# Expert weights loaded in the routing stage, and row products placed ahead of expert products, in a two-layer network

### What does this kernel compute?

```python
# layer 0, 2048 tokens of 256: 64 experts, 6 per token, capacity 48
h = silu(einsum('ech,ehf->ecf', buf, w_gate)) * einsum('ech,ehf->ecf', buf, w_up)
out = einsum('ecf,efh->ech', h, w_down)
# layer 1: 32 experts, 4 per token, every weight a product of low-rank factors
rg = xf @ Rg.T
ru = xf @ Ru.T
g = silu(rg @ Ug_e.T @ Cg_e.T)
u = ru @ Uu_e.T @ Cu_e.T
y += w_e[:, None] * (((g * u) @ Rd.T) @ Ud_e.T @ Cd_e.T)
```

### What was edited?

The weight buffers of the first layer's experts and their semaphores are made outside the stages. The routing stage's queue loads groups 0 and 1 behind the shared expert's weights; in the expert stage the queue loads rows 0, metadata, rows 1, and from group 2 on rows and weights as before. In the last layer's preparation all eight turns and all sixteen row products stand between experts 0 and 1, and the rest of the side work comes three experts earlier.

```diff
+class ExpertWeights:
+    def __init__(self, nc, ctx):
+        sb, _, sem = buffers(nc, ctx)
+        self.gate = [sb(f"e_wg{h}", [P, 4 * KC, F0]) for h in range(2)]
+        self.up = [sb(f"e_wu{h}", [P, 4 * KC, F0]) for h in range(2)]
+        self.down = [sb(f"e_wd{h}", [F0, 4, D]) for h in range(2)]
+        self.ready = [sem(f"e_w_in{h}") for h in range(2)]
+    def load(self, eng, t, n):
+        h = n % 2
+        for dst, w in ((self.gate, "L0_ffn_w_gate"), (self.up, "L0_ffn_w_up")):
+            eng.dma_start(dst[h][:, :, :], t[w][n * 4:(n + 1) * 4].rearrange("e (c p) f -> p (e c) f", p=P)
+                          ).then_inc(self.ready[h], 16)
+        eng.dma_start(self.down[h][:, :, :], t["L0_ffn_w_down"][n * 4:(n + 1) * 4].rearrange("e f d -> f e d")
+                      ).then_inc(self.ready[h], 16)
...
@@ moe0_route, sync
                 sp.dma_start(wsd[:, :], t["L0_ffn_ws_down"]).then_inc(shared_in, 16)
+                for n in range(2):
+                    weights.load(sp, t, n)
                 sp.wait_ge(shared_in, 48)
...
@@ moe0_experts, sync, load(n, h)
-                    for dst, w in ((wg, "L0_ffn_w_gate"), (wu, "L0_ffn_w_up")):
-                        sp.dma_start(dst[h][:, :, :], ...).then_inc(w_in[h], 16)
-                    sp.dma_start(wd[h][:, :, :], ...).then_inc(w_in[h], 16)
...
                     load(n, n % 2)
+                    weights.load(sp, t, n)
...
@@ prepare, tensor
                 gate_turn()
+                for j in range(2, 8):
+                    turn(j)
+                for tile in range(NT):
+                    reduce_x(tile)
                 expert(1)
-                turn(2)
-                turn(3)
-                for tile in range(4):
-                    reduce_x(tile)
-                expert(2)
-                for j in range(4, 8):
-                    turn(j)
-                for tile in range(4, 8):
-                    reduce_x(tile)
-                expert(3)
-                for tile in range(8, 16):
-                    reduce_x(tile)
-                expert(4)
                 shared_turn(0)
                 shared_turn(1)
-                expert(5)
+                expert(2)
                 shared_up(0)
                 shared_up(1)
+                expert(3)
+                shared_p()
+                expert(4)
+                rank()
+                expert(5)
+                place()
                 expert(6)
-                shared_p()
-                expert(7)
-                rank()
-                expert(8)
-                place()
-                expert(9)
                 pe.wait_ge(slot_kept, 2)
...
```

More of the change, by code:

```diff
@@ L694, with moe0_route @@
 SLOTS_AT, WEIGHTS_AT, ID_AT = D, D + 8, D + 16
-def moe0_route(nc, core, t, base, xbuf):
+def moe0_route(nc, core, t, base, xbuf, weights):
     with ExitStack() as ctx:
@@ L908, in _, with moe0_experts @@
                 pool.wait_ge(sent, 16 * NT * K0)
-def moe0_experts(nc, core, t, xbuf, ybuf):
+def moe0_experts(nc, core, t, xbuf, ybuf, weights):
     with ExitStack() as ctx:
@@ L917, in moe0_experts @@
         H = range(2)
-        wg = [sb(f"e_wg{h}", [P, U * KC, F0]) for h in H]
-        wu = [sb(f"e_wu{h}", [P, U * KC, F0]) for h in H]
-        wd = [sb(f"e_wd{h}", [F0, U, D]) for h in H]
+        wg, wu, wd, w_in = weights.gate, weights.up, weights.down, weights.ready
         xg = [sb(f"e_xg{h}", [2 * CAP, 2, D]) for h in H]
@@ L931, in moe0_experts @@
         o_ps = [ps(f"e_ops{r}", [P, 512]) for r in range(2)]
-        w_in = [sem(f"e_w_in{h}") for h in H]
         x_in = [sem(f"e_x_in{h}") for h in H]
@@ L1176, in moe0 @@
         base = sb("m0_base", [P, NT, D])
-        stage(nc, moe0_route, core, t, base, xbuf)
-        stage(nc, moe0_experts, core, t, xbuf, ybuf)
+        first = ExpertWeights(nc, ctx)
+        stage(nc, moe0_route, core, t, base, xbuf, first)
+        stage(nc, moe0_experts, core, t, xbuf, ybuf, first)
         stage(nc, moe0_combine, core, base, ybuf)
@@ L2195 @@
 W_BUFS = 3
-SIDE = [("turn", 0), ("turn", 1), ("down", 0), ("gate", 0), ("turn", 2), ("turn", 3), *[("reduce", tile) for tile in range(4)],
-        *[("turn", j) for j in range(4, 8)], *[("reduce", tile) for tile in range(4, 16)],
+SIDE = [("turn", 0), ("turn", 1), ("down", 0), ("gate", 0), *[("turn", j) for j in range(2, 8)],
+        *[("reduce", tile) for tile in range(NT)],
         ("s_turn", 0), ("s_turn", 1), ("s_up", 0), ("s_up", 1), ("s_p", 0),
@@ L2454, in _ @@
                 gate_turn()
+                for j in range(2, 8):
+                    turn(j)
+                for tile in range(NT):
+                    reduce_x(tile)
                 expert(1)
-                turn(2)
-                turn(3)
-                for tile in range(4):
-                    reduce_x(tile)
-                expert(2)
-                for j in range(4, 8):
-                    turn(j)
-                for tile in range(4, 8):
-                    reduce_x(tile)
-                expert(3)
-                for tile in range(8, 16):
-                    reduce_x(tile)
-                expert(4)
                 shared_turn(0)
                 shared_turn(1)
-                expert(5)
+                expert(2)
                 shared_up(0)
                 shared_up(1)
-                expert(6)
-                shared_p()
-                expert(7)
-                rank()
-                expert(8)
-                place()
-                expert(9)
+                expert(3)
[4 more added lines that the diff above has]
+                place()
+                expert(6)
                 pe.wait_ge(slot_kept, 2)
-                for e in range(10, 14):
-                    shared_in((e - 10) // 2, (e - 10) % 2)
+                for e in range(7, 11):
+                    shared_in((e - 7) // 2, (e - 7) % 2)
                     expert(e)
-                for e in range(14, 16):
-                    shared_out(e - 14)
+                for e in range(11, 13):
+                    shared_out(e - 11)
                     expert(e)
-                for e in range(16, E1):
+                for e in range(13, E1):
                     expert(e)
@@ L2555, in _ @@
                 act.activation(score, found, ACT.Exp).then_inc(exped, 1)
-                keep_expert(4)
+                keep_expert(1)
                 for n in range(2):
                     act.activation(s_ct[n][:, :], side(("s_turn", n))[:, 0:SI], ACT.Copy).then_inc(side_kept, 1)
-                keep_expert(5)
+                keep_expert(2)
                 for n in range(2):
                     act.activation(s_x[n][:, :], side(("s_up", n))[:, 0:SI], ACT.Copy).then_inc(side_kept, 1)
-                keep_expert(6)
+                keep_expert(3)
                 act.activation(s_p[:, :], side(("s_p", 0))[:, 0:SI], ACT.Copy).then_inc(side_kept, 1)
-                for e in range(7, 10):
+                for e in range(4, 7):
                     keep_expert(e)
-                for e in range(10, 14):
-                    n, c = (e - 10) // 2, (e - 10) % 2
-                    act.activation(low.s_up[:, c, n * SI:(n + 1) * SI], side(("s_in", e - 10))[:, 0:SI],
+                for e in range(7, 11):
+                    n, c = (e - 7) // 2, (e - 7) % 2
+                    act.activation(low.s_up[:, c, n * SI:(n + 1) * SI], side(("s_in", e - 7))[:, 0:SI],
                                    ACT.Copy).then_inc(side_kept, 1)
@@ L2572, in _ @@
                 act.activation(low.s_out[:, 0:2, :], out[:, :].rearrange("p (k n) -> p k n", k=2), ACT.Copy).then_inc(side_kept, 1)
-                keep_expert(14)
+                keep_expert(11)
                 last = SI - 2 * P
                 act.activation(low.s_out[0:last, 2, :], side(("s_out", 1))[0:last, 0:D], ACT.Copy).then_inc(side_kept, 1)
-                for e in range(15, E1):
+                for e in range(12, E1):
                     keep_expert(e)
```

### What does the profiler show before the change?

The page is one execution under the profiler, slowest core; times in us unless marked ns, Lnnn a source line. Parts: engine busy times, 40 slices in busy tenths (PEclk is TensorE's granted clock), DMA queues, the critical chain, the costliest instruction groups (busy, mean ns, idle before and its releaser), DMA issues. The chain is left out here.

```text
span 3542.2 us, 49395 instructions
## 1 busy us (share of the span) xinstructions
PE 2753.7 (78%) x15802; PEld 1845.5 (52%) x15803; DVE 1619.4 (46%) x3679; ACT 1143.5 (32%) x2821; POOL 833.7 (24%) x1036
## 2 busy tenths in 40 slices
PE   6276887651982879979799797997979978979976
PEld 3132333330652558666586564865648656645544
DVE  3297001562327364654646546455464553312226
ACT  3000664110001333434334343343433434633321
POOL 0300000155333131412314123141131411420026
PEclk9566998665555789989899898998989989989998
DMA  2994000012543110110101101011010102532222
GB/s 88 127 230 130 0 0 27 0 34 38 139 125 128 55 25 2 48 25 31 24 2 48 25 31 24 2 48 25 31 24 1 36 13 67 185 97 89 89 85 88
DMA packets 294783, 202.17 MB, mean 57 GB/s; under 512 B 126642, under 2 KB 266438, under 8 KB 294615
## 3 DMA queue, kind: packets, MB, share of 16 engines
q1 hardware_dynamic: 278554, 171.52, 18.3%
q0 software_dynamic: 12800, 22.19, 2.0%
q10 hardware_dynamic: 3264, 6.29, 1.6%
HBM read 127.77 MB, written 84.08 MB: 60 GB/s over the span
## 5 line engine op out<-in xcount | busy, mean ns | idle before, releaser
L1555 PE MATMUL h_pair<-xT,h_w 128*128 128x512 f32 x768 | 358.3, 618 | 13.0 <-DMA h_w<-in_L_attn_Wqkv 13.0
L2021 DVE SCALAR_TENSOR_TENSOR h_kq<-h_pair,l_taps,h_kq 128x1021 f32<-128x1021 f32 (+2 forms) x192 | 245.2, 1281 | 101.5 <-ACT h_kq L1791 96.9
L2005 POOL TENSOR_TENSOR h_temp<-h_temp,h_rms 128x512 f32<-128x512 f32 x64 | 66.6, 1040 | 883.8 <-ACT h_rms L1873 847.0
L1555 PEld LDWEIGHTS h_pair<-xT,h_w 128*128 128x128 f32 x768 | 151.9, 200 | 189.2 <-issue 183.8
L1582 PEld LDWEIGHTS h_pair<-ones,h_temp 128*128 128x128 f32 x1024 | 153.9, 239 | 28.5 <-ACT h_temp L1810 23.8
L1582 PE MATMUL h_pair<-ones,h_temp 128*128 128x1 f32 x1024 | 152.2, 283 | 17.2 <-ACT h_temp L1810 17.2
L1566 PE MATMUL h_pair<-h_w,xT 128*128 128x512 f32 x256 | 132.0, 664 | 16.1 <-DVE h_temp L2021 16.1
L481 PE MATMUL a_sc<-a_qs,a_ks 99*128 x384 | 105.9, 348 | 43.7 <-ACT x_tok L533 17.3
L1704 PE MATMUL h_pair<-h_wo,h_temp 128*128 128x256 f32 x512 | 129.4, 396 | 11.0 <-ACT h_temp L1880 11.0
L1589 PE MATMUL h_pair<-h_kq 128*128 128x256 f32 x512 | 135.4, 427 | 0.0
L2093 DVE SCALAR_TENSOR_TENSOR h_temp<-h_temp,l_gates,h_pair 128x128 f32<-128x128 f32 x224 | 62.9, 343 | 156.8 <-PE h_pair L1681 156.8
(11 more groups left out here) (464 smaller groups left out, 6361.3 us busy)
## 6 DMA issues: line engine op xcount, KB each, us to landing
h_de<-l_into SPq DMA_DIRECT2D x8, 2048.0 KB, 7.6
m_y<-a_zero SPq DMA_DIRECT2D x1, 12288.0 KB
m_x<-a_zero SPq DMA_DIRECT2D x1, 12288.0 KB
c_rows<-m_y SPq DMA_DIRECT2D x16, 768.0 KB, 4.3
x_xg<-m_x SPq DMA_DIRECT2D x96, 128.0 KB, 2.1
m_y<-x_yo SPq DMA_DIRECT2D x96, 128.0 KB
qk_parts<-a_parts SPq DMA_DIRECT2D x16, 384.0 KB, 3.5
a_qs<-qk_parts SPq DMA_DIRECT2D x12, 512.0 KB, 57.2
```

Of the source, the lines that this page charges most:

```text
L1555: mm = pe.matmul(to[:, a:a + 512], h_.w[:, ty, c, h * DK:(h + 1) * DK], core.xT[:, c, b * T + a:b * T + a + 512], start=(c == 0), stop=(c ...
L2005: pool.tensor_tensor(h_.og, h_.og, spread(h_.rms[:, :], [P, QH, P]), ALU.mult).then_inc(og_ready, 1)
L2021: step = v.scalar_tensor_tensor(out=to[:, d:T], in0=h_.pair[n][:, 0:T - d], scalar=tap(r, ty, h, k), in1=to[:, d:T], op0=ALU.mult, op1=ALU ...
```

### What were the times without the change?

| | |
|---|---|
| median of 3 runs | 3546.35 us (3539.15 to 3553.33) |
| the profiled execution: its own time, and its span | 3543.96 us, 3542.2 us |
| TensorE / VectorE / ScalarE / GpSimd busy | 78% / 46% / 32% / 24% |
| first-layer scatter, first to last issue | 731.3 to 856.1 us |
| granted clock 890 to 1060 us (first-layer experts) | 0.50 |
| last-layer scatter, first to last issue | 3042.8 to 3123.7 us |
| TensorE busy, 3020 to 3100 us | 20.00 us in each 20 |
| granted clock, 3000 to 3100 us | 1.00 |

### Did it help?

The changed kernel takes 3529.94 us (median of 6 runs, 3528.36 to 3533.76); the kernel before, in the same comparison, 3548.26 us (6 runs, 3539.15 to 3553.33). The two profiled executions differ by 13.0 us (3542.2 and 3529.2 us of span), and the traces account for these.

The account below looks back on a forecast made before the run. Two stages were taken as bound by their last waits: metadata for the first layer's experts, the scatter's end in the last layer's preparation. Savings of 6 + 6.5 = 12.5 us from 3546.35 gave 3534 us, between 3523 and 3545.

Parts of the forecast that it names:

- its first term: First layer's experts: metadata landing 4 to 8 us after an issue at about 867.5 instead of at 879.2; 6 us saved.
- its second: Last layer's preparation: ranking and the scatter's start 9.6 us earlier, of which only 6.5 us are realised.
- the expert products become the end, at about 3120: Last layer's preparation: scatter moved 9.6 us earlier ends at about 3117, so expert products end the stage at about 3120.
- about 2 us of landing: Last layer's preparation: time added after the scatter's last issue, 3123.72 plus 0.96 us, to reach the stage's end.
- the cap: Last layer's preparation: limit the expert products' end sets on the gain, put at 6.5 us of 9.6.
- the 7 of the prediction: Last layer's preparation, before the change: scatter's end 7 us behind ScalarE's last copy at 3119.45 plus 0.36.
- weight buffers starved by the row block: Last layer's preparation: late loads share DMA with the scatter; 15 us of waits, about 3550 us; slower by over 0.5%: 0.05.

### Why was the prediction right, and where it missed?

The main cause of the 16.3 us (ratio 0.9954, interval 0.9944 to 0.9964) is that in each of the two stages the transfer that was waited for last was put earlier: the metadata, which the first products of the first layer's expert stage waited for, 5.4 us in the traces, and the last layer's scatter, which ended the preparation, 7.2 us in the traces and 9.5 us at equal clock. The forecast was 12.5 us less, 3534 us; the measured median is 3529.94 us. That the sum came so near is in part luck: its first term was 0.6 us too high and its second 3 us too low (9.5 at equal clock, against 6.5).

**The first layer: mechanism right, size near.** The prediction named the metadata, not the weights, as what the first products wait for, put its landing 4 to 8 us after its issue, and took 6 us saved. VectorE's work on it began 6.5 us after the issue, the products came 5.4 us earlier counted from the stage's first issue, and the stage ended 5.4 us earlier. With nothing loaded early and only the metadata moved ahead of the weights in the queue, they came 11.21 us after the first issue, against 11.11 us in the changed kernel and 16.47 us before. The early weights as such gave nothing that the queue's order does not give. Over all traces the products came 16.5 and 15.2 us after the first issue with the metadata behind the weights, and 11.0 to 11.6 us in the four with it ahead, so the gain is 3.6 to 5.4 us, depending on which two executions are compared. With the early weights alone the kernel took 0.9987 of the time before (0.9978 to 0.9996).

**The last layer: the shift was right.** Three experts of 3.21 us moved behind the row products were to bring the scatter's start 9.6 us earlier. Between the two profiled executions it was 7.2 us. The rest goes with TensorE's clock, which rose about 10 us instead of 4 us after the preparation's first expert turn (a transposition, its first instruction on TensorE). Two kernels with the same late rise, one with the old order and one with the new, started the scatter 67.8 and 58.2 us after that turn: 9.6 us.

**The step that failed: "the expert products become the end, at about 3120. So only 6.5 us of 9.6 are realised".** It rested on "about 2 us of landing" after the last issue, and that term was mis-sized; by its own rows the cap would be 6.9 us (3126.7 less 3119.8). In the kernel before, GpSimd's last issue ended at 3124.68 us and the next stage's first issue came at 3132.71, 8.0 us later; in the changed kernel the distance is 8.0 us again (3112.14 to 3120.17). From ScalarE's last copy, with half of the scatter left out, it is only 1.4 us. So the term taken as 2 us was 6.6 us (8.0 less 1.4), counted against the end of the products. An estimate from these: before, the products alone would have let the next stage begin at about 3121.2 us (last copy at 3119.81 plus 1.4), so the scatter held it up by 11.5 us and not by the 7 of the prediction, and after a shift of 9.6 us it was still the end. With half of the scatter left out of the changed kernel the next stage began only 1.6 us earlier, which is what the scatter's tail still costs. The next stage's first row before stood in the trace and gave the 8.0 us; the estimate was made without it.

The Trainium skill, page "Perfetto Trace Analysis", section "DMA Instruction — SWDGE (GPSIMD)", says that the end which the profiler shows for a DMA that GpSimd issues is when its descriptors have been generated and not when its data have moved. This trace agrees, but data movement is the small part: the last packets moved at about 3125.7 us, 1 us after the end that the profile shows for GpSimd's last issue, and 7 us without any traffic followed.

**What would have made it slower.** The prediction priced weight buffers starved by the row block at 15 us. The row products ran in a block of 15.72 us without a gap, and in the 80 us from 3020 TensorE was busy 79.84 us, against 80.00 before. With the second half of the scatter left out the last copy ended 145.15 us after the first turn, against 145.17. Between two kernels with the same late rise of the clock, one with the old order and one with the new, the last copy ended at 144.8 and 145.2 us. So the new order cost the expert products 0.4 us, and the stage nothing, as the scatter ended it.

**The sum.** 5.4 and 9.5 us are 14.9 us, where the prediction had 12.5. The 13.0 us between the two profiled executions are fewer mainly because the one before had the early clock and the one after the late (2.3 us). How often each comes in unprofiled runs is open. With the reordered preparation alone the ratio was 0.9964 (0.9950 to 0.9977), 12.8 us; the 9.5 us lie within that interval (8.2 to 17.7), and the 3 us between the two were not pursued.

### What carries over to other kernels?

Look at what the first consumer waits for, not at the largest transfer: here a table of 204 KB behind three weight transfers held VectorE, and with it the copies in front of every product; one line moved in the queue gave the same start of the products as two groups of early weights (11.2 and 11.1 us after the stage's first issue). Measure how far a stage's last GpSimd transfer is from the next stage's first instruction, and how far the last compute instruction is, before you say which of two ends a stage: here 8.0 against 1.4 us. Compare two executions only after checking that TensorE's clock rose at the same place; here, in one pair of executions, a stage's end moved by 2.3 us with identical code.

### What did the runs show of the hardware?

After GpSimd's last indirect transfer in the last layer's preparation, 8.0 us passed until the next stage's first issue in all five traces with the whole scatter, and for about 7 us of them no DMA traffic is seen in the kernel before. The view gives the DMA share and the GB/s in 40 slices of 0.35 us, from 3118 to 3132 us of the kernel before:

```profile
DMA  0045008202800640090046000000000000000000
GB/s 12 0 164 211 0 0 304 70 0 82 293 0 0 222 152 0 0 351 24 0 152 222 0 0 0 0 0 0 0 0 0 0 0 0 0 0 0 0 0 0
```

The last slices with traffic are the 21st and 22nd, up to 3125.7 us. After the first layer's scatter the distance was 10.0 us (857.07 to 867.03), and after the last indirect transfer of the first layer's experts 8.1 us (1049.57 to 1057.69). What fills it was not tried.

TensorE's granted clock was 0.50 from some 12 us ahead of the last layer's first expert turn in all six traces. It rose about 4 us after that turn in two of them (the kernel before, and the one with the early weights alone) and about 10 us after it in four, among them one with the old order of the preparation. In all of them TensorE was busy without a gap from that turn until the clock rose. It had been idle before that turn for 8.30 and 8.47 us in the two with the early rise and for 8.56 to 8.88 us in the four with the late one. Whether the longer idling makes the rise late was not tried.
